# A four-stage graph network on eight cores: first transfers from two engines, the second matrix in halves, idle matmuls between the first products, and a new order of all parts

## What was changed

ScalarE now issues the first matrix's two halves and the attention vectors, which are joined to `wvT` in one transfer; SyncE issues the rest. The second matrix is loaded, rounded and subtracted in two halves. TensorE does both halves of lane 0's first product before `start` and `start_bias`, with three idle matmuls after the first half and three after `start_bias`. The lists of parts of TensorE, ScalarE and VectorE get a new order all through, with the same parts as before; one part of GpSimd's moves.

```diff
-        WARM = 10
+        WARM = 10, 3, 3
 @block.sync
             for c in range(C):
                 sp.dma_start(l0.xa_t[:, c], xT[0][:, c]).then_inc(xt0_loaded[c], 16)
-                part = slice(W_Z + c * D, W_Z + (c + 1) * D)
-                sp.dma_start(w_raw[:, part], wraw[:, part]).then_inc(w0_loaded[c], 16)
-            sp.dma_start(vectors[:], cols).then_inc(vectors_loaded, 16)
-            sp.dma_start(wv_t[:], wvT).then_inc(wv_loaded, 16)
-            load_weights(1)
+            for c in range(C):
+                sp.dma_start(w_raw[:, W_Y2 + c * Y2W:W_Y2 + c * Y2W + D], wraw[:, W_Y2 + c * D:W_Y2 + (c + 1) * D])\
+                  .then_inc(chunk_loaded[1][c], 16)
             load_xt(l1)
+            load_weights(2)
+            load_adj(l0)
+            load_xt(l2)
             ...
-            load_adj(l0)
-            load_weights(2)
             load_adj(l1)
-            load_xt(l2)
             load_x(l0)
+            load_xt(l3)
+            load_adj(l2)
             load_x(l1)
-            load_adj(l2)
-            load_xt(l3)
             load_weights(3)
 @block.tensor
-            def warm():
+            def warm(times):
                 pe.wait_ge(consts, 3)
-                for _ in range(WARM):
+                for _ in range(times):
                     pe.matmul(l2.quarter(0, 0), ones[:], ones[:], start=True, stop=True)
-            warm()
+            warm(WARM[0])
             has_weights(0, 0)
             a_xw1(l0, 0, [0])
             a_xw1(l0, 1, [0])
-            start()
-            start_bias()
+            warm(WARM[1])
             has_weights(0)
             a_xw1(l0, 0, [1])
             a_xw1(l0, 1, [1])
+            start()
+            start_bias()
+            warm(WARM[2])
             has_weights(1)
             a_y2(l0, 0)
             a_y2(l0, 1)
             ...
 @block.scalar
+            def load_first():
+                for c in range(C):
+                    part = slice(W_Z + c * D, W_Z + (c + 1) * D)
+                    act.dma_start(w_raw[:, part], wraw[:, part]).then_inc(chunk_loaded[0][c], 16)
+                act.dma_start(wv_cols[:], wvT).then_inc(wv_loaded, 16)
             ...
+            load_first()
+            start()
             xa_hi(l0, [0])
-            xa_hi(l0, [1])
-            start()
             split_weights(0, 0)
             split_weights(0, 1)
+            xa_hi(l0, [1])
             split_weights(1, 0)
             split_weights(1, 1)
+            split_weights(1, 2)
+            xa_hi(l1)
             split_weights(2)
-            xa_hi(l1)
-            xa_hi(l2)
             ...
 @block.vector
+            lo_of_weights(0, 0)
             xa_lo(l0, [0])
+            lo_of_weights(0, 1)
             xa_lo(l0, [1])
-            lo_of_weights(0, 0)
-            lo_of_weights(0, 1)
             lo_of_weights(1, 0)
             start()
-            start_bias()
             lo_of_weights(1, 1)
+            start_bias()
+            lo_of_weights(1, 2)
             ...
```

More of the change, by code:

```diff
@@ L155, in quarter, with build @@
         return self.bank(n)[:, b * P:(b + 1) * P]
-def build(nc, x, xT, aT, wraw, wvT, cols, bk, cT, out):
+def build(nc, x, xT, aT, wraw, wvT, bk, cT, out):
     with ExitStack() as ctx:
@@ L169, in build @@
         w_lo = sb("w_lo", [P, W_END], F32R)
-        wv_t = sb("wv_t", [P, C, D])
-        vectors = sb("vectors", [P, COLS])
-        at = Carve(vectors)
+        wv_cols = sb("wv_cols", [P, C * D + COLS])
+        at = Carve(wv_cols)
+        wv_t = at.take(C, D)
         aw_c, bv_c, bp_c, b1_c, b2_c, ab_c = (at.take(*shape) for shape in COLUMNS)
@@ L191, in build @@
         wv_loaded = sem("wv_loaded")
-        vectors_loaded = sem("vectors_loaded")
         bias_zeroed = sem("bias_zeroed")
         bias_loaded = sem("bias_loaded")
-        w0_loaded = [sem(f"w0_chunk{c}_loaded") for c in range(C)]
-        w_loaded = [None] + [sem(f"w{n}_loaded") for n in range(1, 8)]
+        chunk_loaded = [[sem(f"w{n}_chunk{c}_loaded") for c in range(C)] for n in range(2)]
+        w_loaded = [None, None] + [sem(f"w{n}_loaded") for n in range(2, 8)]
         w_hi_ready = [sem(f"w{n}_hi_ready") for n in range(8)]
@@ L336, in _ @@
                 sp.dma_start(bias_raw[p0:p0 + 3, :], bk).then_inc(bias_loaded, 16)
-            load_adj(l0)
-            load_weights(2)
             load_adj(l1)
-            load_xt(l2)
             load_x(l0)
+            load_xt(l3)
+            load_adj(l2)
             load_x(l1)
-            load_adj(l2)
-            load_xt(l3)
             load_weights(3)
+            load_adj(l3)
             sp.wait_ge(c_zeroed, 1)
@@ L407, in has_weights @@
             def has_weights(n, part=None):
-                steps = 1 if n > 1 else 2 if part is None else part + 1
+                steps = 1 if n > 1 else n + C if part is None else part + 1
                 pe.wait_ge(w_hi_ready[n], steps)
@@ L662, in start_bias @@
             def start_bias():
-                pe.wait_ge(vectors_loaded, 16)
+                pe.wait_ge(wv_loaded, 16)
                 for c in range(C):
@@ L696, in _ @@
             a_y2(l0, 1)
+            has_consts()
             a_y2(l1, 0)
-            has_consts()
-            a_si(l0)
             a_y2(l1, 1)
             a_xw1(l1, 0)
+            a_si(l0)
+            a_si(l1)
             has_weights(2)
             a_xw1(l1, 1)
-            a_si(l1)
+            has_bias_rows()
+            a_xw0(l1, 0)
+            a_xw0(l0, 0)
             a_rsum(l0)
-            has_bias_rows()
-            a_xw0(l0, 0)
+            a_xw0(l1, 1)
             a_rt(l0)
-            a_xw0(l1, 0)
@@ L710, in _ @@
             a_xw0(l0, 1)
+            a_rsum(l1)
+            a_y2(l2, 0)
+            a_y2(l2, 1)
+            a_rt(l1)
             a_ty2(l0)
[L712 to L716, removed]
             a_si(l2)
-            a_xw0(l1, 1)
             a_ty2(l1)
-            a_xw1(l2, 0)
             a_y2(l3, 0)
             a_y2(l3, 1)
+            a_tz(l0)
             a_rsum(l2)
+            a_si(l3)
+            a_xw1(l2, 0)
@@ L724, in _ @@
+            a_rt(l2)
             a_tz(l1)
-            a_si(l3)
-            a_rt(l2)
+            a_xw1(l3, 0)
             a_xw1(l2, 1)
-            a_xw1(l3, 0)
+            a_xw1(l3, 1)
+            has_weights(3)
+            has_c()
             a_x1t(l0)
+            a_xw0(l2, 0)
             a_ty2(l2)
-            a_xw0(l2, 0)
             a_xw0(l2, 1)
+            a_rsum(l3)
+            a_xpt(l0)
+            a_rt(l3)
             a_tz(l2)
-            has_weights(3)
-            a_xpt(l0)
+            a_ty2(l3)
@@ L736, in _ @@
             a_x1t(l1)
-            has_c()
-            a_xw1(l3, 1)
-            a_rsum(l3)
             a_xp(l0)
             a_xct(l0)
[L742 to L747, removed]
             a_xw0(l3, 0)
-            a_scores(l0, 1)
-            a_x1t(l2)
             a_xw0(l3, 1)
             a_tz(l3)
+            a_scores(l0, 0)
+            a_x1t(l2)
+            a_xpt(l1)
+            a_scores(l0, 1)
@@ L753, in _ @@
+            a_xp(l1)
+            a_xct(l1)
+            a_xpt(l2)
             a_scores(l1, 0)
-            a_xpt(l2)
+            a_xp(l2)
+            a_x1t(l3)
+            a_xct(l2)
             a_xht(l0, 0)
             a_xht(l0, 1)
-            a_x1t(l3)
-            a_xp(l2)
-            a_xct(l2)
             a_scores(l1, 1)
+            a_scores(l2, 0)
             a_xh(l0)
             a_xpt(l3)
-            a_scores(l2, 0)
+            a_scores(l2, 1)
+            has_weights(4)
             a_xht(l1, 0)
@@ L767, in _ @@
             a_xct(l3)
-            a_scores(l2, 1)
             b_x2t(l0)
+            has_weights(6)
             a_xh(l1)
-            a_scores(l3, 0)
-            has_weights(4)
             a_xht(l2, 0)
             a_xht(l2, 1)
+            a_scores(l3, 0)
+            a_xh(l2)
             b_qkv(l0, 0)
-            a_xh(l2)
             a_scores(l3, 1)
@@ L780, in _ @@
             c_ak(l0)
+            a_xht(l3, 0)
+            a_xht(l3, 1)
+            c_wt(l0)
             b_x2t(l2)
-            c_wt(l0)
-            a_xht(l3, 0)
+            has_weights(5)
+            a_xh(l3)
             b_qkv(l1, 0)
             c_wcol(l0)
-            a_xht(l3, 1)
+            b_qkv(l1, 1)
             b_qkv(l2, 0)
-            a_xh(l3)
-            b_qkv(l1, 1)
+            c_ak(l1)
             b_qkv(l2, 1)
-            c_ak(l1)
+            c_wt(l1)
+            b_x2t(l3)
             c_ak(l2)
             c_ax(l0)
-            c_wt(l1)
             c_wt(l2)
-            b_x2t(l3)
-            has_weights(5)
-            c_h1(l0)
             c_wcol(l1)
             b_qkv(l3, 0)
+            c_h1(l0)
             c_wcol(l2)
-            has_weights(6)
             b_qkv(l3, 1)
             c_s2(l0)
+            has_weights(7)
+            c_ak(l3)
             c_s2_lo(l0)
-            c_ak(l3)
+            c_ax(l1)
+            c_wt(l3)
             c_h2(l0)
```

(208 more changed lines are left out.)

12 lines of the change are left out of this document (2 added, 10 removed).

## The computation

```python
def L0(X, A):                               # the stage that the start of the kernel works on
    Xw = X @ Wv + bv
    e = leaky_relu((Xw @ aw[:d])[:, None, :] + (Xw @ aw[d:])[:, :, None] + ab, 0.2)
    T = A * exp(e);  T = T / (T.sum(-1, keepdims=True) + 1e-12)
    H, Xk = 0, X
    for k in range(3):
        H = H + Xk @ Wk[k] + bk[k]
        Xk = T @ Xk
    return relu(H)
# L1: 8 heads, tanh(A * (Xp C) Xp^T) @ Xp; L2: softmax(sum(q k^T * A)) * (x Wv)
# L3: three layers adj @ (x W) + b with relu between
x = layernorm(x + L0(x, adj));  x = layernorm(x + L1(x, adj))
x = layernorm(x + L2(x, adj));  x = layernorm(x + L3(x, adj))
```

## Where the time went without the edit

| | |
|---|---|
| device time, three executions | 124.19, 124.9 and 137.0 us, median 124.9 |
| the profiled execution: time / span of its slowest core | 125.1 / 123.3 us |
| spans of the eight cores | 120.9 to 123.3 us |
| TensorE busy, matmuls | 114.1 us, 93% |
| VectorE busy | 83.0 us, 67% |
| ScalarE busy | 60.1 us, 49% |
| GpSimd busy | 17.8 us, 14% |
| read from HBM | 5.16 MB |

### Its profile

One profiled execution on the slowest core, in us unless ns is written; L12 is line 12 of the kernel. 1 busy time (PEld: TensorE's weight loads), 2 busy tenths in 40 slices (PEclk: granted clock), 3 DMA queues, 4 the chain that ended last, 5 costly groups with the idle time before them and its releaser, 6 DMA issues.

```text
span 123.3 us, 2458 instructions; the slowest of 8 cores (120.9 to 123.3 us)
## 1 busy us (share of the span) xinstructions
PE 114.1 (93%) x940; PEld 104.2 (84%) x940; DVE 83.0 (67%) x251; ACT 60.1 (49%) x125; POOL 17.8 (14%) x36
## 2 busy tenths in 40 slices
PE   6899999999999999999988989998999999999920
PEld 6888999999999988887967867986888999999800
DVE  0315623648691873879779997899887965297891
ACT  4404530614155772839685544126538294987300
POOL 7007000000220020020020220040031020121260
PEclk9999999999999999999999999999999999999999
DMA  3799899300000000000000000000000000002205
GB/s 84 174 242 308 267 240 252 114 0 0 3 5 0 0 3 5 0 0 0 5 0 0 0 5 0 0 0 0 8 0 0 0 0 5 0 4 81 85 0 170
DMA packets 5590, 6.35 MB, mean 52 GB/s; under 512 B 966, under 2 KB 4294, under 8 KB 5580
## 3 DMA queue, kind: packets, MB, share of 16 engines
q1 hardware_dynamic: 5580, 6.21, 17.5%
HBM read 5.16 MB, written 1.05 MB: 50 GB/s over the span
## 4 chain that ended last, share of the span: by engine, by line
PE 78%; DVE 11%; DMA 3%; ACT 2%; issue 1%; POOL 1%; SPq 1%; POOLq 1%; DVEq 0%
PE ps L365 12%; PE ps L366 10%; PE ps L367 10%; PE ps L395 6%; PE ps L530 4%; PE ps L602 3%; PE ps L597 3%; PE ps L598 3%; PE ps L488 3%; DVE space L1205 3%; PE ps L466 3%; DMA space<-in_xT 3%; PE ps L388 3%; PE ps L643 2%; DVE st L1101 2%; PE ps L506 2%
## 5 line engine op out<-in xcount | busy, mean ns | idle before, releaser
L1438 POOL TENSOR_TENSOR rs<-ve,neg_half 128x2 f32<-128x2 f32 (+1 forms) x20 | 13.3, 667 | 95.0 <-DVE ve L1117 95.0
L365 PE MATMUL ps<-w_hi,split 128*128 128x256 f32 (+2 forms) x64 | 22.5, 351 | 0.7 <-ACT w_hi L869 0.6
L366 PE MATMUL ps<-w_lo,split 128*128 128x256 f32 (+2 forms) x64 | 20.3, 318 | 0.0
L367 PE MATMUL ps<-w_hi,split 128*128 128x256 f32 (+2 forms) x64 | 20.2, 316 | 0.0
L874 ACT ACTIVATE space<-ps 128x512 f32<-128x512 f32 x20 | 11.8, 595 | 7.3 <-PE ps L540 3.7
L365 PEld LDWEIGHTS ps<-w_hi,split 128*128 128x128 f32 x64 | 13.6, 212 | 2.1 <-ACT w_hi L869 0.9
L1124 DVE TENSOR_SCALAR space<-space,mv,rs 128x256 f32<-128x256 f32 x32 | 11.9, 406 | 4.1 <-POOL rs L1438 3.9
L366 PEld LDWEIGHTS ps<-w_lo,split 128*128 128x128 f32 x64 | 13.7, 214 | 0.2
L367 PEld LDWEIGHTS ps<-w_hi,split 128*128 128x128 f32 x64 | 13.6, 212 | 0.0
L1101 DVE BATCH_NORM_STATS2 st<-space 128x6 f32<-128x256 f32 x32 | 12.3, 418 | 0.3
L1205 DVE TENSOR_TENSOR space<-ps,space 128x1024 f32<-128x1024 f32 x8 | 9.8, 1219 | 3.0 <-PE ps L530 3.0
(11 more groups left out here) (98 smaller groups left out, 237.8 us busy)
## 6 DMA issues: line engine op xcount, KB each, us to landing
w_raw<-in_wraw SPq DMA_DIRECT2D x6, 256.0 KB, 6.9
space<-in_x SPq DMA_DIRECT2D x4, 256.0 KB, 6.2
out<-space SPq DMA_DIRECT2D x8, 128.0 KB, 1.7
space<-in_xT SPq DMA_DIRECT2D x3, 256.0 KB, 6.7
space<-in_aT SPq DMA_DIRECT2D x4, 128.0 KB, 6.1
w_raw<-in_wraw SPq DMA_DIRECT2D x1, 384.0 KB, 6.7
space<-in_xT SPq DMA_DIRECT2D x2, 128.0 KB, 2.9
w_raw<-in_wraw SPq DMA_DIRECT2D x2, 128.0 KB, 3.6
```

The lines of the kernel that those rows point to most:

```text
L365: pe.matmul(dst, left[1], right[0], start=start, stop=False, skip_group_check=True)
L366: pe.matmul(dst, left[0], right[1], start=False, stop=False, skip_group_check=True)
L367: return pe.matmul(dst, left[0], right[0], start=False, stop=stop, skip_group_check=True)
L1438: pool.tensor_tensor(t.rs[n][:, part], t.ve[n][:, part], neg_half[:, part], ALU.pow)\
```

## Forecast, written ahead of the run

TensorE, busy 93% of the span, was taken to bound the kernel nearly everywhere. From 124.9 us, 2.1 us for the start and 0.2 us for the middle were subtracted, giving 122.6 us, range 120.8 to 124.6.

## Measured

Faster: a run takes 4.4% less time than it did.

The changed kernel takes 119.42 us (median of four runs, 118.70 to 122.72), the kernel before 124.92 us. In the run of 122.72 us one core lags the others by about 4 us; such runs count as slow and stay out of the ratios. The ratio is 0.956, with a 95% interval of 0.945 to 0.967: faster by 4.4%. The forecast of 122.6 us with a range down to 120.8 us was too high.

What follows compares the result with a forecast made beforehand.

Steps and rivals of the forecast that it cites:

- The middle: TensorE's idle time, 1.1 us in 60 to 80 and 0.8 us in 80 to 100 us: new order recovers 0.2 us.
- The start: Up to 17.18 us: full-width work raises TensorE's clock at about 8 to 10 us, gaining 1.6 to 2.3 us, say 2.1.
- The idle matmuls: Three after the first product keep full-width work going to about 9 us; three more cover the column chain, about 1.5 us.
- The case for the other side: At the start, clock not rising earlier or falling in tiny products: idle matmuls cost 2.8 against 0.6 us gained; 127.1 us.
- What the forecast said about the operands: At the start, earlier operands let the first product follow at 5.85 us, 0.6 us gained; second matrix's products at 12.0 to 12.6.

## Afterwards

### Why the prediction was wrong

The 5.5 us have two causes of equal size, and the forecast had one of them: the new start, at which it aimed, and the new order of the later parts, which it put at 0.2 us. With the old start and only the new order of the later parts the kernel took 122.08 us, 3.0 us less than before. With the new start and the old order it took 122.04 us, also 3.0 us less. The two ratios, 0.9755 and 0.9786, multiply to 0.955, and the whole change measured 0.956.

**The middle: wrong, and the step that failed.** The forecast took 0.2 us for the new order, since TensorE's idle time in 60 to 100 us was only 1.9 us, and held that a new order "can only recover idle time". The new order brought 3.0 us. TensorE's idle time was the wrong bound: on core 1 it fell by 1.35 us after 20 us, and TensorE won 2.6 us there. Its matmul records last 0.28 us, while dense products start every 0.12 us, so short waits between them count as busy. Summed as the distance from start to start beyond the median of each kind, TensorE's waits after 20 us were 17.3 us before and with the new start alone, and 14.6 us with the new order, alone or in the whole change; most of the difference lies in the head scores and the key products. What made these waits shorter is argued and not shown. The chain that ended last gives a hint: from 59 to 72 us it runs over VectorE's score products (1.1 to 1.2 us each) and its normalisation, not over TensorE, so the order of VectorE's work could be worth more than TensorE's idle time. One piece of the order was priced: with the last four weight matrices split late, among the scores, as before, the changed kernel took 120.67 us, 1.25 us more. But the early place alone, in the old order, made the kernel 1.1 us slower (123.17 against 122.04 us). Which of the other moves carry the rest was not tried, and stays open.

**The start: right in its direction and kind, short in size, and told of the exception.** The forecast gave it 2.1 us, from a clock that would rise earlier. It brought 3.0 us. The mechanism is another on seven of the eight cores: there the clock had already risen by 5 to 7 us, and fell back when TensorE ran into the two-column products and the waits around them (granted 0.50 in 10 to 15 us on core 1, products of 0.42 us). Which of the two makes it fall was not tried. The forecast read only the slowest core, on which it had not risen before 17 us. Such a core is real, but not the rule: with the old start the clock came up only at 14.0 to 17.5 us on 4 of 24 traced cores, with the new one at 7.3 us at the latest on all 40. What the mean core gained with the new start alone, 2.0 us, agrees with the forecast's 2.1 by luck, as it comes from another clock course on most cores; the rest is that the cores then end within 0.6 us of each other instead of 2.4 us, and the time is that of the slowest.

**The idle matmuls: right on seven of eight cores.** The forecast had them keep the clock up, through the two-column products as well. Without the six later ones the changed kernel took 120.95 us, 1.5 us more: the clock fell on six cores, which spanned 117.4 to 119.1 us, and did not on two, which spanned 116.3 and 116.4 us. With them it still fell on one core (granted 0.66 in 10 to 15 us), and that core, with 118.3 us, was the slowest. The case for the other side, that they would cost 2.8 us at the lower level, did not come about in the changed kernel. The Trainium skill, in "TensorE: Matmul & The Clock Gate", section "HAM oscillation — how this bites in real kernels", has a waiting TensorE fall back to half rate. The traces agree in part: before, TensorE had 1.05 us of gaps and twelve two-column products in 6 to 10 us on core 1, and was granted 0.50 in 10 to 15 us; but without the six later idle matmuls one core had 1.38 us of gaps in that stretch and kept 1.00.

**What the forecast said about the operands: wrong for the first product, too late for the second matrix.** The forecast had the first product follow the ten idle matmuls at 5.85 us, 0.6 us sooner, as its operands would come earlier. It came at 5.73 instead of 6.46 us on the slowest cores, but only since the clock rose during the ten idle matmuls; the wait ahead of it was 0.59 against 0.61 us, and over the eight cores its mean start did not move (5.97 and 5.94 us). The second matrix's products came at 9.8 to 10.8 us, not the forecast 12.0 to 12.6 us; before, seven cores had them at 10.0 to 12.1 us and only the eighth at 12.15 us. The same six idle matmuls put into the kernel before, with its own transfers, held the clock on seven cores of the traced run. The cores that did not lag gained 0.9 us in the mean, and one of them nothing: its TensorE waited 1.4 us until the second matrix and its two columns were split, and 0.8 us for lane 1's low part. The eighth core did not get its clock up before 17.5 us and spanned 124.7 us; that kernel took 126.3 us in the median and 123.2 us at best. Of the 2.0 us that the new start gives the mean core, about 1 us goes with the six idle matmuls; what the early transfers, the matrix in halves and the order of the first products bring each was not tried. The Trainium skill, in "DMA: Bandwidth & Descriptors", section "Issuing engines are not separate DMA queues", has a second issuing engine save only the time of issue. The trace agrees: 302 GB/s before and 301 GB/s after in 10 to 15 us on core 1.

### What to carry to other kernels

Where TensorE reads as busy nearly all the time, do not take its idle time as the bound on what a new order can bring: look at the stretches in which the chain of waits runs over another engine, and sum TensorE's start-to-start distances. Where the time is that of the slowest of several cores, read the start of each core, not only of the slowest: here seven of eight told of a clock that fell, and the slowest told of one that came late. Idle matmuls between first products can hold the clock, but they pay less where TensorE then waits for operands, and they cost time on a core whose clock is still low.

### What the runs showed of the hardware

The same program gets different clocks on different cores in one execution. Without the six later idle matmuls two cores kept the full clock through 6 to 20 us and six fell to 0.50 for a part of it, with spans of 116.3 to 119.1 us. In the kernel before, one core of eight ran its products at 0.42 us until 17 us after ten idle matmuls that kept TensorE busy from 1.21 to 5.85 us, while the others were up by about 7 us. The granted clock that the profile shows for that core in this time is 1.00, and only the durations tell.

The traced executions give 64 cores. This is how the clock went on them up to 20 us:

| start of the kernel | cores | came up only at 14.0 to 17.5 us | up by 7.3 us, then fell | up by 7.3 us and held |
|---|---|---|---|---|
| old, no later idle matmuls (kernel before; new order alone) | 16 | 3 | 13 | 0 |
| old, with six (idle matmuls alone) | 8 | 1 | 0 | 7 |
| new, no later idle matmuls | 8 | 0 | 6 | 2 |
| new, with six (changed kernel; new start alone; splits late; splits early) | 32 | 0 | 2 | 30 |

The six later idle matmuls go with a clock that holds, with either start. The late rise was seen only with the old start, both with and without them.
